# One sum for the second feed-forward product, and a new order of the round

## What was changed

The second feed-forward product becomes one sum of eight chunks for each m (`w2_0`, `w2_1`), placed near the end of TensorE's round; `w2a` and its two adds on VectorE are gone. The third tile's scores (i = 2) come ahead of the transposes `hr`, and the transposes of the second tile's probabilities ahead of `gate1`. Chunks 4 and 5 of the first product come before `x_by_feature`. The values are projected before the keys, and the transposed denominators come last. VectorE, ScalarE and the ring of banks follow; the hand-made exceptions in the banks are dropped.

```diff
-        ring = ["y2r0", "y2r1", "wo0", "wo1", "ex", "yr0", "yr1", "x2r0", "x2r1", "up0", "up1", "ta0", "tb0",
-                "proj", "hr0", "hr1", "g1", "ta1", "tb1", "w1_0", "w1_1", "w1_2", "w1_3", "g2",
-                "w2a_0", "ta2", "tb2", "w2a_1", "xr0", "xr1", "w1_4", "w1_5", "w1_6", "w1_7", "ta3", "tb3",
-                "q0", "q1", "k0", "k1", "resp0", "resp1", "ct0", "ct1", "w2b_0", "v0", "v1", "w2b_1"]
+        ring = ["y2r0", "y2r1", "wo0", "wo1", "ex", "yr0", "yr1", "x2r0", "x2r1", "up0", "up1", "ta0", "tb0", "proj",
+                "hr0", "hr1", "ta1", "tb1", "g1", "w1_0", "w1_1", "w1_2", "w1_3", "g2",
+                "ta2", "tb2", "w1_4", "w1_5", "xr0", "xr1", "w1_6", "w1_7", "ta3", "tb3",
+                "q0", "q1", "v0", "v1", "k0", "k1", "resp0", "resp1", "w2_0", "w2_1", "ct0", "ct1"]
         bank_of = {use: i % 4 for i, use in enumerate(ring)}
-
-        bank_of["y2r0"], bank_of["y2r1"] = 2, 1
-        bank_of["wo0"], bank_of["wo1"] = 0, 3
-        for use in ring[ring.index("proj"):]:
-            bank_of[use] = (0, 3, 2, 1)[bank_of[use]]
...
-            def ff2(half, m, s, j):
-                ps = bank(f"w2{'ab'[half]}_{m}", post_dve, f"w2{'ab'[half]}_{m}", s, j)
-                first, end = half * HF, (half + 1) * HF
-                for f in range(first, end):
+            def ff2(m, s, j):
+                ps = bank(f"w2_{m}", post_dve, f"w2_{m}", s, j)
+                for f in range(FC):
                     if m == 0:
                         pe.wait_ge(post_dve.sem, post_dve.at(f"ff{f}", s))
-                    last = mm(ps[:], w2[:, f, m * P:(m + 1) * P], big[:, f, :], start=(f == first), stop=(f == end - 1))
-                last.then_inc(*post_pe.step(f"w2{'ab'[half]}_{m}"))
+                    last = mm(ps[:], w2[:, f, m * P:(m + 1) * P], big[:, f, :], start=(f == 0), stop=(f == FC - 1))
+                last.then_inc(*post_pe.step(f"w2_{m}"))
...
-                if att: context(0, j, j)
+                if att: context(0, j, j); scores(2, j, j)
                 if post:
                     pe.wait_ge(post_dve.sem, post_dve.at("norm", p))
                     to_features("hr", ptok, post_pe, post_dve, "hl", p, j)
+                if att: probs_t(1, j, j)
                 if rear: gate1(r, j)
-                if att: scores(2, j, j); probs_t(1, j, j)
                 if post: ff1(range(HF), p, j)
                 if rear: gate2(r, j)
                 if att: scores(3, j, j); context(1, j, j)
-                if post: ff2(0, 0, p, j)
                 if att: probs_t(2, j, j)
-                if post: ff2(0, 1, p, j)
                 if att: context(2, j, j)
+                if post: ff1(range(HF, HF + 2), p, j)
                 if front: x_by_feature(f, j)
-                if post: ff1(range(HF, FC), p, j)
+                if post: ff1(range(HF + 2, FC), p, j)
                 if att: probs_t(3, j, j)
-                if front: project_f("q", wq, front_act, f, j); project_f("k", wk, front_act, f, j)
+                if front: project_f("q", wq, front_act, f, j)
                 if att: context(3, j, j)
+                if front: project("v", wv, front_act, f, j); project_f("k", wk, front_act, f, j)
                 if rear: response(r, j)
+                if post: ff2(0, p, j); ff2(1, p, j)
                 if att: denominators(j, j)
-                if post: ff2(1, 0, p, j)
-                if front: project("v", wv, front_act, f, j)
-                if post: ff2(1, 1, p, j)
...
                 if front: norm(tok, fmv[:, 1], frs[:, 1, 1], front_dve, 1, front_pool, f)
-                if post: ff2a(p)
                 if att: softmax(3, j)
+                if post: ff(range(HF, HF + 2), p)
                 if front: modulate(f)
                 if att: denominators(2, j)
-                if post: ff(range(HF, FC), p)
+                if post: ff(range(HF + 2, FC), p)
                 if att: denominators(3, j)
                 if rear: strength(r); response(r)
+                if post: ff2(0, p); ff2(1, p)
                 if att: normalise(j)
-                if post: ff2b(0, p)
-                if post: ff2b(1, p)
...
+                if att: probs(1, j)
                 if rear: gate1(r)
-                if att: probs(1, j)
...
-                if front: queries(f); keys(f)
+                if front: queries(f)
                 if att: context(j)
-                if front: values(f)
+                if front: values(f); keys(f)
```

More of the change, by code:

```diff
@@ L619, in build @@
         T = range(ST)
-        front_pe = Done(sem("front_pe"), ["ex", "up0", "up1", "xr0", "xr1", "q0", "q1", "k0", "k1", "v0", "v1"])
+        front_pe = Done(sem("front_pe"), ["ex", "up0", "up1", "xr0", "xr1", "q0", "q1", "v0", "v1", "k0", "k1"])
         front_dve = Done(sem("front_dve"), ["ex", "up0", "up1", "stat0", "aggr0", "norm0", "beta", "stat1", "aggr1", "norm1",
@@ L625, in build @@
         fetch_pool = Done(sem("fetch_pool"), ["gnow", "upb"])
-        front_act = Done(sem("front_act"), ["q0", "q1", "k0", "k1", "v0", "v1"])
+        front_act = Done(sem("front_act"), ["q0", "q1", "v0", "v1", "k0", "k1"])
         att_pe = Done(sem("att_pe"), ["sc0", "sc1", "ta0", "tb0", "o0", "sc2", "ta1", "tb1", "sc3", "o1",
@@ L635, in build @@
         w1s = [[f"w1_{f}" for f in range(half * HF, (half + 1) * HF)] for half in range(2)]
-        post_pe = Done(sem("post_pe"), ["wo0", "wo1", "yr0", "yr1", "hr0", "hr1"] + w1s[0] + ["w2a_0", "w2a_1"]
-                       + w1s[1] + ["w2b_0", "w2b_1"])
+        post_pe = Done(sem("post_pe"), ["wo0", "wo1", "yr0", "yr1", "hr0", "hr1"] + w1s[0] + w1s[1] + ["w2_0", "w2_1"])
         ffs = [[f"ff{f}" for f in range(half * HF, (half + 1) * HF)] for half in range(2)]
         post_dve = Done(sem("post_dve"), ["wo0", "wo1", "stat", "aggr", "norm", "hl0", "hl1"] + ffs[0]
-                        + ["w2a_0", "w2a_1"] + ffs[1] + ["w2b_0", "w2b_1"])
+                        + ffs[1] + ["w2_0", "w2_1"])
         post_pool = Done(sem("post_pool"), ["eps", "rstd"])
@@ L913, in rnd @@
                     user[b] = done, step, back - 1
-                if rear: to_tokens("y2r", rear_pe, rear_dve, "rot", "w2b_1", r, j)
+                if rear: to_tokens("y2r", rear_pe, rear_dve, "rot", "w2_1", r, j)
                 if post: out_proj(p, j)
@@ L1062, in ff, with ff2 @@
                                            ALU.mult).then_inc(*post_dve.step(f"ff{f}"))
[L1064 to L1072, removed]
+            def ff2(m, s):
+                dve.wait_ge(post_pe.sem, post_pe.at(f"w2_{m}", s))
+                v.scalar_tensor_tensor(yt[:, m, :], rb(f"w2_{m}"), col("b2", m), yt[:, m, :], ALU.add,
+                                       ALU.add).then_inc(*post_dve.step(f"w2_{m}"))
             def rotate(s):
```

## What the kernel has to compute

```python
x = _ln(src) * (1.0 + scale) + shift
q = (x @ Wq + bq)...; k = (x @ Wk + bk)...; v = (x @ Wv + bv)...
scores = einsum('bhqd,bhkd->bhqk', q / sqrt(16), k) + attention_bias   # masked
probs = softmax(scores)
ctx = einsum('bhqk,bhkd->bhqd', probs, v)
x = x + (ctx @ Wo + bo)
h = _ln(x) * g2 + beta2
ff = _gelu2(h @ W1 + b1) @ W2 + b2          # _gelu2(x) = x * sigmoid(1.702 x)
return x + ff
```

## Baseline

| quantity | value |
|---|---|
| median of 3 runs | 1407.24 us (1406.0 to 1413.3) |
| profiled execution, its own time | 1412.92 us |
| profiled execution, span | 1411.1 us |
| PE busy | 1178.6 us, 84% |
| DVE busy | 962.7 us, 68% |
| ACT busy | 571.3 us, 40% |
| POOL busy | 472.2 us, 33% |
| PE busy from 400 to 1200 us | 725.46 of 800 us |
| DVE busy from 400 to 1200 us | 580.89 of 800 us |
| granted TensorE clock from 400 to 1200 us | 0.98 |

### Profiler output for the unedited kernel

One profiled execution on the slowest core, in us unless ns is written; L12 is line 12 of the kernel. 1 busy time (PEld: TensorE's weight loads), 2 busy tenths in 40 slices (PEclk: granted clock), 3 DMA queues, 4 the chain that ended last, 5 costly groups with the idle time before them and its releaser, 6 DMA issues.

```text
span 1411.1 us, 22677 instructions
## 1 busy us (share of the span) xinstructions
PE 1178.6 (84%) x7424; PEld 714.7 (51%) x7424; DVE 962.7 (68%) x1958; ACT 571.3 (40%) x1026; POOL 472.2 (33%) x525
## 2 busy tenths in 40 slices
PE   2488737688989898989898989898989989898986
PEld 2344424355555555555555555555555555554643
DVE  3788834574958686867777776767676868685643
ACT  1211104345454444444445453536363535353422
POOL 2011124424343434343433433434343434332110
PEclk9999998799999999999999999999999999999997
DMA  4122130202020202020202020202020101110000
GB/s 149 64 81 86 63 105 4 83 16 67 16 83 15 82 6 91 4 92 0 97 0 97 0 97 0 84 12 72 24 71 25 62 34 61 36 59 15 16 1 30
DMA packets 27603, 70.62 MB, mean 50 GB/s; under 512 B 4725, under 2 KB 11449, under 8 KB 27577
## 3 DMA queue, kind: packets, MB, share of 16 engines
q1 hardware_dynamic: 25528, 68.18, 14.3%
q0 software_dynamic: 2048, 2.10, 0.5%
HBM read 59.78 MB, written 10.49 MB: 50 GB/s over the span
## 4 chain that ended last, share of the span: by engine, by line
issue 43%; POOL 18%; PE 11%; DVE 10%; ACT 2%; POOLq 1%; DMA 0%; DVEq 0%; ACTq 0%
POOL fs L1313 4%; POOL wsel L1290 3%; PE ps_l L879 2%; POOL x L1331 2%; POOL xt L1308 2%; POOL frs L1302 2%; PE ps_l L817 2%; PE ps_l L863 2%; POOL rcx L1319 2%; DVE fs L971 2%; ACT kbd L1188 1%; DVE tok L1019 1%; DVE xt L1040 1%; DVE yt L1067 1%; PE ps_l L836 1%
## 5 line engine op out<-in xcount | busy, mean ns | idle before, releaser
L879 PE MATMUL ps_l<-big,w 128*128 128x512 f32 x512 | 244.7, 624 | 1.2 <-DVE xin L1109 1.2
L1313 POOL TENSOR_TENSOR fs<-fs,mx 128x1024 f32<-128x1024 f32 x64 | 126.9, 1982 | 187.2 <-DVE mx L973 187.2
L879 PEld LDWEIGHTS ps_l<-big,w 128*128 128x128 f32 x512 | 99.8, 203 | 104.7 <-issue 100.9
L1215 ACT ACTIVATE tz<-ps_l,tanh_b 128x512 f32<-128x512 f32 x128 | 88.2, 689 | 151.4 <-PE ps_l L863 134.2
L1061 DVE SCALAR_TENSOR_TENSOR big<-tz 128x512 f32<-128x512 f32 x128 | 129.1, 1034 | 25.0 <-ACT tz L1216 24.7
L1071 DVE SCALAR_TENSOR_TENSOR yt<-ps_l,cols,yt 128x512 f32<-128x512 f32 x32 | 24.0, 751 | 145.4 <-PE ps_l L879 145.4
L1331 POOL TENSOR_TENSOR x<-x,tz 128x1024 f32<-128x1024 f32 x16 | 37.7, 2354 | 210.9 <-DVE tz L1081 210.9
L1172 ACT ACTIVATE ptr<-ps_l 128x512 f32<-128x512 f32 x128 | 69.6, 597 | 87.2 <-PE ps_l L757 87.2
L971 DVE TENSOR_TENSOR fs<-ps_s,fs 128x1024 f32<-128x1024 f32 x64 | 77.6, 1213 | 30.8 <-PE ps_s L746 30.4
L1167 ACT ACTIVATE fs<-fs 128x1024 f32<-128x1024 f32 x64 | 67.7, 1057 | 73.5 <-POOL fs L1313 73.1
L1188 ACT ACTIVATE kbd<-ps_l,kbias,par 128x512 f32<-128x512 f32 x128 | 87.4, 789 | 16.5 <-PE ps_l L817 16.5
(11 more groups left out here) (223 smaller groups left out, 2306.5 us busy)
## 6 DMA issues: line engine op xcount, KB each, us to landing
fs<-in_fside SPq DMA_DIRECT2D x64, 512.0 KB, 3.3
xin<-in_x SPq DMA_DIRECT2D x32, 512.0 KB, 3.4
out<-xin SPq DMA_DIRECT2D x16, 512.0 KB, 3.0
w<-in_w SPq DMA_DIRECT2D x2, 1024.0 KB
gel<-gout SPq DMA_DIRECT2D x16, 128.0 KB, 1.7
gcur<-gel SPq DMA_DIRECT2D x16, 128.0 KB, 2.4
wsel<-in_expert_w,gnow POOLq DMA_INDIRECT x64, 2.4
wada<-in_wada SPq DMA_DIRECT2D x1, 512.0 KB
```

Source lines behind the costliest of these rows:

```text
L879: last = mm(ps[:], w2[:, f, m * P:(m + 1) * P], big[:, f, :], start=(f == first), stop=(f == end - 1))
L1215: fn(tz[:, f % 2, 0, :], rb(f"w1_{f}"), ACT.Tanh, bias=tanh_b1[:, f:f + 1], scale=0.851)
L1313: gp.tensor_tensor(fs[i][:], fs[i][:], mx[:, i, :].unsqueeze(2).to_broadcast([P, H, S]), ALU.subtract).then_inc(*att_pool.step(f"sub{i}"))
```

## A guess before measuring

TensorE was taken to bound the round, VectorE its middle. 7.3 - 1.6 = 5.7 us, less 0.9 and 0.4, gave 4.4 us a round: 62 us in fourteen, cut to 57, so 1464 us, range 1420 to 1492.

## Measured

The edit cost 6.2% of the run time.

The kernel after takes 1502.59 us (median of four executions, 1487.56 to 1503.05) against 1409.62 us before (also four, one more than in the table of the kernel before): it is slower by 93 us. With two more executions of the kernel after, 1484.88 and 1502.38 us, the ratio of the means is 1.0621, 95% interval 1.0546 to 1.0696. The profiled execution has a span of 1485.8 us, 74.7 us more than before.

A forecast was written before the change was run, and what follows sets the result against it.

The forecast's parts named there:

- The mechanism of the loss: VectorE paces the round's middle, so queries still start near 761.1; behind them TensorE has 7.3 us more product a round.
- the term for the granted clock: Second product's first batch, at the round's end: it ran 0.9 us long and need not do so again.
- The middle stays as long: Round's middle, up to the queries: VectorE's chain hardly shortens, TensorE meets new waits, queries still start near 761.1.
- The end grows by 7.3 us of product less 1.6 of waits, 5.7 in all: Behind the queries: 7.3 us more product; 2.0 us of the keys' wait back, less about 0.4 for their bank.
- An earlier first chunk of the first product gives back 0.4 us: First product's first chunk: starting earlier, it takes 0.4 us off each round.
- Five us off for rounds in which VectorE is free: Rounds with free VectorE: a little less loss there, taking fourteen rounds' 62 us to 57 us.
- The other way out: Whole round: VectorE moves ahead with TensorE, three waits of 5.2 us less 0.5 go, 1341 us; chance of faster 0.12.

The follow-up runs named there:

- the second profile: The kernel after, unchanged, executed and profiled once more: 1501.73 us, with a span of 1499.9 us.
- the first profile: The kernel after, unchanged, in its first profiled execution: a span of 1485.8 us, 74.7 us more than before.

## Review

### Why the prediction was right in direction and too small

The forecast was 1464 us, 57 us slower, in a range that ended at 1492 us. Measured were 1502.6 us, 93 us slower. The mechanism of the loss was forecast rightly; the term for the granted clock was wrong, in size and sign, and it is most of what is missing.

**The main cause.** The first four chunks of the second product, two groups of matmuls of 3.6 to 3.7 us each, stood in the middle of the round, where VectorE sets the pace and TensorE had to wait anyway. The change moved them to the end, where TensorE sets the pace. The middle kept its length (47.88 against 47.76 us) with 6.0 us less TensorE work in it, and the end grew from 22.88 to 28.04 us. Merging the product alone in the old order took the kernel from 1410.8 to 1524.6 us; keeping the new order but putting the four-chunk halves back in the middle, with VectorE's adds of them, gave 1411.2 us, no difference. Between that kernel and the one after, at full clock, the middle shrank by 1.0 us (48.91 to 47.88), for VectorE's adds, and the end grew by 6.9 (21.18 to 28.04).

**The middle stays as long: right.** The forecast read it from a VectorE chain with hardly a gap up to the normalisation. It named TensorE's new waits as 1.5 us for an exponential, 0.9 for the readout of its transposes, 3.0 for the normalised rows and 3.4 up to the queries. Measured were 1.56, 0.74, 3.16 and 2.99 (1.94 and 1.05). One new wait of 1.0 us early in the middle was not forecast. VectorE's products of chunks 4 and 5, now ahead of the shift and scale of the input, took 2.99 us and not 2. Neither moved the queries, but some of this is luck: the new order lengthened the middle by 1.2 us and the adds that went shortened it by 1.0.

**The end grows by 7.3 us of product less 1.6 of waits, 5.7 in all: nearly right.** It was 5.2: TensorE worked 6.8 us more in it and waited 1.6 us less. The wait for the keys fell from 2.0 to 0.8 us; the one at the start of a round, for VectorE, expected unchanged at 0.9, fell to 0.6.

**An earlier first chunk of the first product gives back 0.4 us: wrong by that amount.** The chunk did start 0.4 us earlier in its round (21.3 us behind the round's first transposes, 21.6 before), but the queries did not, since they hang on VectorE. By luck this error and the one in the end cancel: 5.3 us a round was forecast for full clock, and 5.3 measured.

**A batch of the second product ran 0.9 us long before and need not do so again, so 0.9 us a round comes off: this step failed.** This is the batch, behind TensorE's wait for the keys, in the kernel before:

```profile
700.04 1.11 PE L779 MATMUL ps_l<-ident,rcx 128*128 128x128 f32 x4 [2.02 <-ACT kbd L1188]
700.95 4.61 PE L879 MATMUL ps_l<-big,w 128*128 128x512 f32 x8
```

It took 4.61 instead of 3.60 us at a lower clock. After the change the product did run at full clock in every round, 13.99 us for its 32 matmuls, with a wait of 0.8 us ahead of it. But the low clock didn't go, it moved: now waits of 1.9 and 0.7 to 1.1 us stand right ahead of the queries, and these took 6.28 instead of 3.69 us. Before, the 14 full rounds average 1.2 us over the fastest round (71.79 against 70.63); after, in the profile with a span of 1499.9 us, which stands for the median, 2.2 us (78.10 against 75.92). So instead of 0.9 us less there is 1.0 us more: 1.9 us a round, 27 us in 14 rounds. With matmuls of no use placed in the waits the kernel took 1478.8 us instead of 1502.6, and the queries 3.6 to 3.9 us. The same two waits and slow queries (5.4 to 6.7 us in 11 of 14 rounds) are there with the product back in its old place, so they come with the new order and not with the product alone. Which of the waits brings the clock down was not tested singly.

**Five us off for rounds in which VectorE is free: wrong.** The 14 full rounds hold 88.3 of the 88.8 us between the spans before and after, and the others neither gave nor took. Clock and this deduction, 27 and 5 us, are the whole gap between the forecast's 57 us and the 88.8 us between the spans of 1411.1 and 1499.9 us. The medians differ by 93 us and not by 88.8, since the profiled execution before was 3.3 us above its median and the second one after 0.9 us below.

**The other way out, 1341 us if VectorE didn't pace the middle and moved ahead with TensorE:** it did not. With part of VectorE's softmax sums left out, so that it finished the normalised rows 1.1 us earlier, a round at full clock became 1.1 us shorter in the kernel before (70.63 to 69.54; 1410.1 to 1397.3 us in all) and in the kernel after (75.92 to 74.84). VectorE was the pacer of the middle in both.

The Trainium skill, page "TensorE: Matmul & The Clock Gate", section "HAM oscillation — how this bites in real kernels", describes a loop whose waits bring the clock down each time round, so that work behind the wait starts cold. That loop waits for a DMA; here TensorE waits for other engines, in several shorter waits with work between them. Otherwise this case's trace agrees: in twelve rounds in a row of the second profile the queries stand behind waits of up to 1.9 us and run in 6.3 instead of 3.7 us. But in the first profile one round with the same two waits ahead of its queries (1.96 and 1.05 us, queries at 942.53 us) kept the full clock on them, so the waits alone don't decide it.

### What to carry to other kernels

Before a product is moved, ask who paces the stretch that it leaves and the one that it enters. Here TensorE's work inside the stretch that VectorE paces was free, and the same work where TensorE paces cost nearly its full length: 6.9 us a round, for 1.0 us that removing VectorE's adds gave. A wait that TensorE loses is a gain only where nothing else sets the end of that stretch: the wait for the normalised tokens went and that for the keys fell to 0.8 us, and with the product in its old place the time was the same to 0.1%. When a change moves TensorE's waits, price the low clock behind them too, at its new place: here it took 2.2 us of a round of 78.1, 1.2 before, and useless matmuls in the waits took 24 us off the kernel.

### What the runs showed of the hardware

- The same program ran with its low-clock stretches in different places. In one execution of the kernel after the rounds took 75.9, 77.6 or 78.6 us, in another twelve in a row took 78.5 us with the low clock on the queries each time. Its executions lie between 1485 and 1503 us.
- In this kernel a low clock cost time only where TensorE paces. In the profile at 1485.8 us the clock fell once at 705 us, behind the wait of 3.16 us for the normalised rows, and the chunks behind the normalised rows ran at 1.05 us a pair instead of 0.63; the round still took 75.91 us, since VectorE was the pacer. In the next round it fell on the queries (5.39 us) and the round took 77.62.
- Where the low clock fell went with where the waits stand. With a wait of 2.0 us ahead of the second product (before, and with the merge alone) the queries always ran in 3.70 us and the product's first batch was slow in most rounds. With 0.8 us there and 1.9 and 1.1 us ahead of the queries (the new order, with and without the merge) the product always ran at full clock and the queries were slow in most rounds.
- The mean clock of an execution says little. Four executions near 1502.6 us had 0.885 or 0.935. In the profile at 0.885 much of the low clock lies in the setup (0.50 from 100 to 160 us), which hardly lengthened it: the first out projection begins at 282.85 us, against 282.30 us at 0.951.
- VectorE's two products of chunks 4 and 5 took 2.99 us while GpSimd subtracted (2.28 us), where two of them took 1.64 us elsewhere in the round. The forecast had 2 us. The Trainium skill, page "SBUF — State Buffer", says that a VectorE instruction with two inputs in SBUF contends with GpSimd's reads; the trace agrees, as these products have two inputs in SBUF and the subtraction reads SBUF, and both are longer together (the subtraction takes 1.90 us elsewhere). No run here takes the two apart.
